# Third buffer for doubled q and stacked k, weighting in pairs of units, maxima from slot 3, one-input last comparison

**Profiler page.** How to read it: one execution, slowest core, us unless ns; L and a number is a source line. 1 busy time by engine, 2 the same in 40 slices (tenths; PEclk the granted TensorE clock), 3 DMA queues, 4 the chain that set the end, 5 groups by cost and what they waited for, 6 DMA issues and landing times. The chain is left out here.

```text
span 658.6 us, 6910 instructions; the slowest of 8 cores (653.2 to 658.6 us)
## 1 busy us (share of the span) xinstructions
PE 565.0 (86%) x2302; PEld 277.2 (42%) x2302; DVE 437.6 (66%) x814; ACT 280.4 (43%) x462; POOL 332.9 (51%) x158
## 2 busy tenths in 40 slices
PE   1757899798799879869987996999998997999885
PEld 0434453343354334324433542444334454544453
DVE  7658579679269647926973792664127768888475
ACT  2545444344334424533442443343443312788621
POOL 9300858759567846855785776676961200000000
PEclk9957999899989979998997999899997899999999
DMA  8092811820740271073017106200000000000000
GB/s 215 36 204 92 190 65 43 188 77 1 168 127 1 49 175 65 0 158 112 1 33 159 65 0 145 48 1 1 1 0 0 1 0 1 0 1 1 1 1 16
DMA packets 15957, 40.27 MB, mean 61 GB/s; under 512 B 3617, under 2 KB 6049, under 8 KB 15922
## 3 DMA queue, kind: packets, MB, share of 16 engines
q1 hardware_dynamic: 15922, 39.83, 24.2%
HBM read 6.20 MB, written 0.26 MB: 10 GB/s over the span
## 5 line engine op out<-in xcount | busy, mean ns | idle before, releaser
L575 POOL TENSOR_TENSOR prob_sum<-prob_sum,probs 128x1024 f32<-128x1024 f32 x92 | 245.2, 2666 | 85.8 <-ACT probs L649 79.7
L649 ACT ACTIVATE probs<-ps_s 128x512 f32<-128x512 f32 x256 | 146.5, 597 | 188.3 <-PE ps_s L829 185.2
L721 DVE TENSOR_REDUCE maxima<-ps_p 128x1 f32<-128x512 f32 x224 | 146.6, 683 | 117.8 <-PE ps_p L868 116.4
L837 PE MATMUL ps_o<-probs,v_tm 128*64 128x512 f32 x512 | 143.2, 639 | 0.0
L868 PE MATMUL ps_p<-k_hi_lo,q_hi_twice 128*128 128x512 f32 x224 | 101.4, 467 | 29.3 <-issue 22.9
L828 PE MATMUL ps_s<-q_hi_twice,k_hi_lo 128*128 128x512 f32 x256 | 115.8, 452 | 6.1 <-DMA q_lo_shift<-shift_fm 3.1
L829 PE MATMUL ps_s<-q_lo_shift,k_hi_one 128*128 128x512 f32 x256 | 104.4, 408 | 0.0
L828 PEld LDWEIGHTS ps_s<-q_hi_twice,k_hi_lo 128*128 128x128 f32 x256 | 50.7, 198 | 85.4 <-ACT probs L649 68.9
L868 PEld LDWEIGHTS ps_p<-k_hi_lo,q_hi_twice 128*128 128x128 f32 x224 | 43.0, 197 | 89.9 <-issue 67.3
L575 POOL TENSOR_TENSOR prob_sum<-probs 128x1024 f32<-128x1024 f32 x16 | 38.8, 2422 | 69.1 <-ACT probs L649 69.1
L1703 POOL TENSOR_TENSOR rest_fm<-h_fm_e,x_fm 128x256 f32<-128x256 f32 x2 | 1.4, 724 | 129.4 <-DVE h_fm_e L1732 129.4
(11 more groups left out here) (274 smaller groups left out, 637.0 us busy)
## 6 DMA issues: line engine op xcount, KB each, us to landing
swapped<-rot SPq DMA_DIRECT2D x30, 256.0 KB, 2.4
q_hi_twice<-swapped SPq DMA_DIRECT2D x28, 256.0 KB, 4.4
k_hi_lo<-rot SPq DMA_DIRECT2D x16, 256.0 KB, 5.9
q_lo_shift<-rot SPq DMA_DIRECT2D x16, 256.0 KB, 7.0
k_hi_lo<-swapped SPq DMA_DIRECT2D x14, 256.0 KB, 5.4
k_hi_one<-swapped SPq DMA_DIRECT2D x14, 256.0 KB, 7.4
q_hi_twice<-q_hi_twice SPq DMA_DIRECT2D x4, 256.0 KB, 4.1
x_tm<-in_x SPq DMA_DIRECT2D x2, 256.0 KB, 2.8
```

What stands on the lines that cost most here:

```text
L575: pool.tensor_tensor(prob_sum[c][:], first[:], probs[u % 4][:], ALU.add).then_inc(added, 1)
L649: act.activation(probs[u % 4][:, h], ps_s[:, i % BANKS], ACT.Exp, scale=DH ** -0.5).then_inc(exp_done, 1)
L721: dve.tensor_reduce(maxima[:, c, j:j + 1], ps_p[:, bank], AX.X, ALU.max).then_inc(prep_read[bank], 1)
L837: last = pe.matmul(ps_o[own[h], :], t.v_tm[:, k], probs[u % 4][:, h], start=(k == 0), stop=(k == TT - 1))
```

**Old kernel.**

| | before |
|---|---|
| profiled execution, time / span of the slowest core | 660.43 us / 658.6 us |
| spans of the 8 cores | 653.2 to 658.6 us |
| busy: PE / DVE / ACT / POOL | 565.0 / 437.6 / 280.4 / 332.9 us |
| L837 weighting matmuls, 512 | 143.2 us busy |
| L868 maxima matmuls, 224 | 101.4 us busy, 29.3 us idle before them |
| L721 reductions of maxima, 224, mean | 683 ns |
| L672, L677, L687 rope passes, means | 1492, 1801, 1943 ns |
| L575 additions of probabilities, 92, mean | 2666 ns |

**Task.**

```python
h = layernorm(x) * ln_scale + ln_bias
q = rope(up_q(down_q(h)));  k = rope(up_k(down_kv(h)));  v = up_v(down_kv(h))   # 16 heads of 64
scores = einsum('bhqd,bhkd->bhqk', q, k) / sqrt(64)
attn = softmax(scores, axis=-1)          # over all 1024 keys, float32
x = layernorm(x + (attn @ v) @ w_out.T + x)
# then: experts (top 2 of 8), causal attention with 1 + s + s*s/2, three low-rank-adapted MLP blocks
```

**Patch.**

`q_hi_twice` and `k_hi_lo` get three buffers instead of two. The copies into them wait for the scores of three pairs back instead of two; the wait for two pairs back now stands before the copies into `q_lo_shift` and `k_hi_one`, and the copy of k's low part comes ahead of it. From step 2 on the maxima run from slot 3 to slot 41, four in five slots, instead of slot 6 to slot 40 with up to two a slot. The second and third slots of other work are shifted (sums, output projection, scaling, split of the low part). Weighting is done after every odd unit, for the units three and two back, in place of one after every unit. The last comparison of maxima is a reduction of one operand over its two chunks. A smaller reserve for DMA descriptors makes room in memory.

```diff
+DMA_SCRATCH = 1024
@@ class Step
-            self.maxima = [0] * 6 + [1, 1, 1] + [1, 1, 2] * 2 + [1, 1, 1] + [1, 1, 0] * 6 + [1, 1, 2, 1, 1]
-            self.maxima += [0] * (3 * UNITS - len(self.maxima))
+            self.maxima = [0] * 3 + [1, 1, 1, 1, 0] * 7 + [1, 1, 1, 1] + [0] * 6
-            self.vector = rope_at(n + 2, (18, 21, 24, 27, 30, 33), (43, 45))
+            self.vector = rope_at(n + 2, (18, 21, 24, 27, 30, 33), (36, 43))
@@
-SUMS_AT, OUT_AT = (6, 29), (18, 39)
+SUMS_AT, OUT_AT = (11, 35), (21, 46)
-SCALE_AT = (3, 10)
+SCALE_AT = (4, 12)
+LAST_SCALE_AT = (3, 10)
+AHEAD = 3
@@ latent_attention
-    q_hi_twice = [[sb(f"q_hi_twice{p}{h}", [P, S], F32R) for h in range(2)] for p in range(2)]
-    k_hi_lo = [[sb(f"k_hi_lo{p}{h}", [P, S], F32R) for h in range(2)] for p in range(2)]
+    q_hi_twice = [[sb(f"q_hi_twice{p}{h}", [P, S], F32R) for h in range(2)] for p in range(AHEAD)]
+    k_hi_lo = [[sb(f"k_hi_lo{p}{h}", [P, S], F32R) for h in range(2)] for p in range(AHEAD)]
@@ sync: copies of pair m
-            p = m % 2
+            p, wide = m % 2, m % AHEAD
             sp.wait_ge(hi_done, 2 * m + 1)
-            if m >= 2:
-                sp.wait_ge(qk_done, 2 * UNITS * (m - 1))
+            if m >= AHEAD:
+                sp.wait_ge(qk_done, 2 * UNITS * (m - AHEAD + 1))
...
             sp.wait_ge(lo_done, 2 * (m + 1))
+            for h in range(2):
+                sp.dma_start(raw(k_hi_lo[wide][h], other[h]), k_lo[own[h]]).then_inc(lo_placed[h], 16)
             if m < 2:
                 sp.wait_ge(const_set, CONSTS)
-            for h in range(2):
-                sp.dma_start(raw(k_hi_lo[p][h], other[h]), k_lo[own[h]]).then_inc(lo_placed[h], 16)
+            else:
+                sp.wait_ge(qk_done, 2 * UNITS * (m - 1))
             for h in range(2):
                 sp.dma_start(raw(q_lo_shift[p][h], own[h]), q_lo[own[h]]).then_inc(rest_placed[h], 16)
@@ greater
-            dve.tensor_tensor(shift_tm[:], maxima[:, 0], maxima[:, 1], ALU.max).then_inc(max_done, 1)
+            dve.tensor_reduce(shift_tm[:], maxima[:].rearrange("p c j -> p j c"), AX.X, ALU.max).then_inc(max_done, 1)
@@ tensor
-                if n >= 0 and u >= 2:
-                    weigh(n, u - 2)
-                elif n > 0:
-                    weigh(n - 1, UNITS - 2 + u)
+                if u % 2 and UNITS * n + u >= 3:
+                    for before in (3, 2):
+                        weigh(*divmod(UNITS * n + u - before, UNITS))
```

More of the change, by code:

```diff
@@ L489, in sync @@
         for m in range(PAIRS):
-            p = m % 2
+            p, wide = m % 2, m % AHEAD
             sp.wait_ge(hi_done, 2 * m + 1)
-            if m >= 2:
-                sp.wait_ge(qk_done, 2 * UNITS * (m - 1))
+            if m >= AHEAD:
+                sp.wait_ge(qk_done, 2 * UNITS * (m - AHEAD + 1))
             (q_hi, k_hi), (q_lo, k_lo) = ([x[:].bitcast(F32) for x in xs] for xs in (swapped if m else first_hi, rot))
             for h in range(2):
-                sp.dma_start(raw(q_hi_twice[p][h], own[h]), q_hi[own[h]]).then_inc(kept_placed[h], 16)
+                sp.dma_start(raw(q_hi_twice[wide][h], own[h]), q_hi[own[h]]).then_inc(kept_placed[h], 16)
             for h in range(2):
-                sp.dma_start(raw(q_hi_twice[p][h], other[h]), q_hi[own[h]]).then_inc(kept_placed[h], 16)
+                sp.dma_start(raw(q_hi_twice[wide][h], other[h]), q_hi[own[h]]).then_inc(kept_placed[h], 16)
             sp.wait_ge(hi_done, 2 * (m + 1))
@@ L504, in sync @@
                     sp.dma_start(k_halves[h][other[h]].bitcast(F32), k_hi[own[h], 0:QC]).then_inc(half_placed[h], 16)
-                sp.dma_start(raw(k_hi_lo[p][h], own[h]), k_hi[own[h]]).then_inc(kept_placed[h], 16)
+                sp.dma_start(raw(k_hi_lo[wide][h], own[h]), k_hi[own[h]]).then_inc(kept_placed[h], 16)
             sp.wait_ge(lo_done, 2 * (m + 1))
+            for h in range(2):
+                sp.dma_start(raw(k_hi_lo[wide][h], other[h]), k_lo[own[h]]).then_inc(lo_placed[h], 16)
             if m < 2:
                 sp.wait_ge(const_set, CONSTS)
-            for h in range(2):
-                sp.dma_start(raw(k_hi_lo[p][h], other[h]), k_lo[own[h]]).then_inc(lo_placed[h], 16)
+            else:
+                sp.wait_ge(qk_done, 2 * UNITS * (m - 1))
             for h in range(2):
@@ L576, in gpsimd @@
                     for i in range(2):
-                        if n >= 1 - i and u == SCALE_AT[i]:
+                        if n >= 1 - i and u == (LAST_SCALE_AT if n == PAIRS - 1 else SCALE_AT)[i]:
                             scale(2 * n - 1 + i)
@@ L814, in scores @@
         def scores(n, u, h):
-            p = n % 2
+            p, wide = n % 2, n % AHEAD
             c, k = divmod(u, TT)
@@ L827, in scores @@
             q, keys = slice(c * QC, (c + 1) * QC), slice(k * P, (k + 1) * P)
-            pe.matmul(ps_s[:, bank], k_hi_lo[p][h][:, keys], q_hi_twice[p][h][:, q], start=True, stop=False)
+            pe.matmul(ps_s[:, bank], k_hi_lo[wide][h][:, keys], q_hi_twice[wide][h][:, q], start=True, stop=False)
             pe.matmul(ps_s[:, bank], k_hi_one[p][h][:, keys], q_lo_shift[p][h][:, q], start=False, stop=True).then_inc(qk_done, 1)
@@ L865, in maximum @@
                 pe.wait_ge(lo_placed[h], 16 * (m + 1))
-            p = m % 2
+            wide = m % AHEAD
             bank = free_bank("max", m, j, c)
-            pe.matmul(ps_p[:, bank], q_hi_twice[p][h][:, k * P:(k + 1) * P], k_hi_lo[p][h][:, c * QC:(c + 1) * QC],
+            pe.matmul(ps_p[:, bank], q_hi_twice[wide][h][:, k * P:(k + 1) * P], k_hi_lo[wide][h][:, c * QC:(c + 1) * QC],
                       start=True, stop=True).then_inc(prep_full[bank], 1)
@@ L1912 @@
     from concourse.bass_utils import run_bass_kernel_spmd
-    nc = bacc.Bacc("TRN2", target_bir_lowering=False, num_devices=CORES)
+    nc = bacc.Bacc("TRN2", target_bir_lowering=False, num_devices=CORES, dynamic_dma_scratch_size=DMA_SCRATCH)
     cores = lay_out(inputs)
```

**After the run.** Slower: a run takes 0.73% more time than it did.

The changed kernel takes 665.41 us (median of 4 runs, 665.22 to 666.0) against 660.32 us before: ratio 1.0073, 95% interval 1.0051 to 1.0095. It is slower, where 655.5 us had been forecast.

A forecast was written before the change was run, and what follows sets the result against it. Middle steps were taken as bound by a cycle of turn, copies, first maximum and a full TensorE and VectorE stretch. Steps 2 to 5 +3, steps 0, 1, 6 -7, last step -1: sum -5 us, so 655.5 us, range 645 to 663.

The forecast's parts named there:

- The price of a pair: TensorE weighting: a second narrow block costs about 0.86 us; pairing saves 0.25 us a pair, 16 us if TensorE alone set the pace.
- The comparison: Before the turn of the maxima: the one-input comparison takes most of the 1.66 us wait, up to 11 us over seven turns.
- The third buffer gives little: Copies behind the turn: first copy of q starts about 0.9 us earlier, first maximum after about 13.6 us instead of 14.7.
- Steps 2 to 5 come out 0.8 us longer each: Middle steps: VectorE's about 25 us absorbs the pairing gain, about 2 us lies between first maximum and slot 18; +3 us together.
- Steps 0, 1 and 6, not so bound, give 2 to 3 us each, 7 together: Steps not bound by the middle steps' cycle: each gets 2 to 3 us shorter, -7 us together.
- The last step gives 1 us: Last step of attention: 1 us shorter.
- The way to a slower kernel: VectorE's bursts, with more maxima between rope passes, hold TensorE 2 us more in each of six steps: 667 us; slower 0.15.

**Why the prediction was wrong.**

The change made the kernel slower, 665.41 us against 660.32. The main cause is where the work was placed, joined to the weighting in pairs. The pairs alone made the kernel of before faster: 656.98 us, ratio 0.9934. With the third buffer and the one-input comparison added, but maxima, sums and outputs in their old slots, it took 657.77 us, again 0.9934. With the new slots it takes 665.41, ratio 1.0073. So the placement costs 1.4%: 659.2 less 651.3 is 7.9 us of mean span over the 8 cores in the profiled executions, and over all executions the two kernels stand 9.6 us apart (659.3 and 649.7). Little of the 7.9 us is in steps 0 and 1 (0.7); 1.9 are in steps 2 to 5, 3.6 in step 6, 1.2 behind the last turn and 0.4 ahead of the first. With single weighting everywhere, the rest of the change had a ratio of 1.0032.

How it costs is shown in step 6, where no rope work is left. The first maximum needs copies that are queued behind the turn of the maxima, and it came 13.08 us after the turn with slot 6 and 13.11 with slot 3. Wanting it sooner only makes TensorE stop sooner: with pairs and this order alone the idle time ahead of it was 7.99 us instead of 3.83, and step 6 took 54.1 instead of 49.3 us. The unit of work in between was not saved, it was moved behind the wait. In the changed kernel itself this idle time was 5.40 us in step 6, against 3.79 with the old slots and order. At the other end of the step the last maximum now stands behind a pair of weightings instead of ahead of it. There TensorE waited 1.2 us for the comparison in each of steps 2 to 5, where it did not wait with the old order; what this wait costs by itself was not measured.

A second loss is the pairs' own, in steps 0 and 1, which took 6.2 us more than before. With single weighting in these two steps alone the kernel took 659.28 us, ratio 0.9997, and they took 107.5 instead of 113.7 us. Two blocks were then in the wrong place. One more weighting (1.98 us) waited behind the first maximum of step 1, and TensorE idled 8.78 us ahead of it against 5.87 with single weighting. And the turn of step 1 stood behind a whole pair: the comparison was done 2.38 us before it. With that pair moved behind the turn, step 1 took 1.9 us less; how the rest of its loss divides was not measured.

Point by point:

- **The price of a pair** (a second narrow block costs about 0.86 us, a pair saves 0.25, 16 us in all if TensorE alone set the pace). The first part was right: from a pair to the next matmul it is 1.87 us, as forecast, and TensorE's busy time fell by 15.4 us. That it does not set the pace alone was right too. The Trainium skill, TensorEngine Tiling (Array Packing), Key Properties, has it that a change of the tiling mode drains TensorE. That fits: the weighting uses 64 columns and the scores 128, and scores behind a weighting take 0.50 us in the trace, others 0.40.
- **The comparison** (most of 1.66 us before the turn, up to 11 us over seven turns). Its size was wrong. The instruction fell from a median of 2032 ns to 186 ns, but TensorE's waits for it only from 9.5 to 6.3 us: two more maxima and the low part's pass (1.60 us) now come in the same stretch of VectorE, from the sine multiply to the comparison's end, and this took 25.07 us against 25.36. In step 1 the pair took its place. With pairs and the old placement the long comparison cost next to nothing, as it is done beside a pair: TensorE waited for it 0.5 us in the whole kernel, which took 656.98 us, and 657.77 with the short one and the third buffer. Of the long one the Trainium skill, SBUF — State Buffer, 🔬 SBUF: two separate sides, says that a VectorE instruction with two SBUF inputs and a GpSimd instruction that reads SBUF exclude each other, the one that starts second waiting for the whole of the other. The trace of the kernel before fits that: the comparison of step 3 took 2.03 us for 16 elements a row and ended at 280.79 us, and GpSimd's additions ended at 280.76. No run here changed GpSimd alone.
- **The third buffer gives little** (the copy is queued behind the turn; the first maximum after about 13.6 us instead of 14.7). Right that it is little: with two buffers the kernel took 668.49 us and the mean span was 1.2 us longer. The first maximum came sooner than forecast, after 12.5 to 13.0 us in steps 2 to 6, but mostly not by the buffer: with two it came after 12.7 to 13.5 us.
- **Steps 2 to 5 come out 0.8 us longer each**, because VectorE's 25 us absorb the gain and a unit lies between first maximum and slot 18. In kind that was right: VectorE's stretch took 25.07 us, and from the first maximum to the sine multiply it took 1.0 to 1.5 us more. The size was off, the steps came out 0.3 us longer each.
- **Steps 0, 1 and 6, not so bound, give 2 to 3 us each, 7 together.** This is the step that failed. They lost 5.3 us: step 0 +1.1, step 1 +5.1, step 6 −0.9. I had taken them as bound by TensorE's work without reading them. I had also said that TensorE would idle longer ahead of the first maximum, and put no price on it. In step 6 the pairs alone gave 4.8 us, and the placement took 3.6 of a like gain back. In step 1 the first maximum comes 23.6 us after the turn, by way of six rope passes, ScalarE and the copies, and TensorE waits for it; work saved ahead of such a wait is worth nothing, and work moved past it costs in full. In step 0 the loss also comes from the pairs: with single weighting and the new slots it took 43.8 us, 0.6 less than before, so the sums and the normalisation (1.7 us on VectorE), which now stand right ahead of its comparison, do not lengthen it by themselves. With pairs they come behind a whole pair, and with pairs and the old slots the pair stands between comparison and turn instead: 45.5 and 47.5 us.
- **The last step gives 1 us.** It gave 2.2: from the last turn to the first matmul of the stage behind attention 49.1 us became 46.9.
- **The way to a slower kernel** (VectorE's bursts hold TensorE 2 us more in each of six steps, 667 us). The time came near, for the most part by another way: on the slowest core the waits for reduced maxima rose from 5.8 to 12.7 us over the whole kernel, 6.9 us where 12 were feared, while those for the comparison at the turn fell from 9.5 to 6.3 us, and the steps that this would have lengthened, 2 to 6, came out 0.3 us longer together.

What stays open: the stages behind attention, which the change does not touch, were 1.8 us shorter in the profiled execution as a mean over the cores (3.0 with pairs alone on the kernel before), and varied by several us between cores of one kernel. The two parts of the placement, the order of the maxima and the shifted slots, were not separated cleanly. New slots with the old maxima order took 668.86 us and new order with old slots 670.18, both more than the two together, and why is not shown; the second of these kernels also had two buffers and the two-input comparison.

**What to carry to other kernels.**

Before moving work in an in-order engine, find the wait that its stretch hangs on and ask on which side of it each block stands: a block pulled earlier gains only if what it waits for comes earlier too, and every block that it overtakes is paid behind the wait. Merging two small blocks into one saves switches, but the merged block must not stand right ahead of an instruction that the critical chain needs; steps that look alike in the code (here 0 and 1 against 2 to 5) have to be read one by one. When a change has several parts, time the part with the plain saving alone: here it was a gain of 0.66% that the other parts turned into a loss of 0.73%.

**What the runs showed of the hardware.**

A wait can cost TensorE more than its length. In step 1 of the kernel after, idle times of 4.70 and 2.98 us with little work between left it at the lower of its two clocks, 1.2 GHz, behind the first maximum (128.90 us). In the kernel before it was at the lower clock too, but earlier, behind idle times of 1.71 and 1.49 us; it stood idle 1.18 us ahead of the first maximum and ran at full clock behind it. The busy us by stretch of the kernel after (PE, PEld, DVE, ACT, POOL, then the granted clock, 1.00 being 2.4 GHz, the DMA share and GB/s):

```profile
125.00:127.00 2.00, 0.93 (x3) 0.20 (x1) 0.10 (x1) 1.35 (x3) 2.00 (x1) 0.50 0.85 219
127.00:129.00 2.00, 0.10 (x1) 0.13 (x1) 0.00 (x0) 0.00 (x0) 1.53 (x2) 0.50 0.98 262
129.00:131.00 2.00, 2.00 (x6) 1.11 (x8) 0.71 (x2) 0.44 (x1) 1.12 (x1) 0.50 1.04 223
131.00:133.00 2.00, 2.00 (x8) 0.57 (x10) 0.68 (x1) 0.15 (x1) 1.77 (x1) 0.64 1.04 231
```

The kernel before, in a stretch ahead of its first maximum (124.92 us) and in two behind it:

```profile
121.00:123.00 2.00, 2.00 (x5) 0.39 (x6) 1.09 (x3) 0.69 (x2) 1.72 (x1) 0.50 1.04 262
125.00:127.00 2.00, 1.81 (x8) 0.75 (x8) 1.14 (x2) 0.60 (x1) 0.98 (x2) 1.00 1.01 209
127.00:129.00 2.00, 2.00 (x11) 1.24 (x7) 1.25 (x3) 0.47 (x1) 2.00 (x2) 1.00 1.06 227
```

Matmuls of 512 columns that follow each other start 0.43 us apart at the lower clock and 0.23 at the higher. In the kernel after the lower one lasted about 3.5 us behind the first maximum of step 1, of which nearly half was lost. This does not explain what single weighting in steps 0 and 1 gave back: that kernel ran at the lower clock behind its first maximum as well, with a granted clock of 0.50 from 125 to 129 us. The copies run at like rates in both kernels, 219 to 262 GB/s in the rows of the kernel after and 209 to 262 in those of the kernel before.
